# A fused state-space and ternary feed-forward layer on eight cores: the last chunk of tokens scanned in two halves

**Profile.** How to read it: one execution, slowest core, us unless ns; L and a number is a source line. 1 busy time by engine, 2 the same in 40 slices (tenths; PEclk the granted TensorE clock), 3 DMA queues, 4 the chain that set the end, 5 groups by cost and what they waited for, 6 DMA issues and landing times.

```text
span 2525.8 us, 33874 instructions; the slowest of 8 cores (2461.3 to 2525.8 us)
## 1 busy us (share of the span) xinstructions
PE 1896.2 (75%) x8822; PEld 874.5 (35%) x8822; DVE 1877.7 (74%) x2048; ACT 1485.9 (59%) x2441; POOL 1321.4 (52%) x1118
## 2 busy tenths in 40 slices
PE   6253675656578777677898888888967888786987
PEld 3021332222134333233444344434423434342433
DVE  1293795969898867677988989889799898954430
ACT  3283797859565688677445577784445666410530
POOL 1163675747666554345666566666665666740000
PEclk9586897877689988788999999999979999898999
DMA  9999999998896488877675536565645373557577
GB/s 154 215 240 132 259 258 238 204 217 248 253 276 183 147 241 227 221 248 191 185 237 168 173 113 161 157 155 162 211 144 162 107 177 107 142 184 245 186 191 194
DMA packets 418554, 487.10 MB, mean 193 GB/s; under 512 B 275936, under 2 KB 321376, under 8 KB 417888
## 3 DMA queue, kind: packets, MB, share of 16 engines
q1 hardware_dynamic: 415072, 463.83, 65.6%
q0 software_dynamic: 3296, 21.10, 6.5%
HBM read 389.43 MB, written 99.75 MB: 194 GB/s over the span
## 4 chain that ended last, share of the span: by engine, by line
PE 32%; DVE 18%; DMA 18%; ACT 10%; issue 9%; SPq 8%; DVEq 4%; POOL 1%; ACTq 0%; another core or an unknown queue 0%; POOLq 0%
PE ps L1447 10%; DVE H_t L1325 10%; PE ps L1468 7%; PE u_ps L1494 3%; ACT a_t L1000 3%; PE ps L1398 3%; PE y_ps L1479 3%; PE ps L1457 3%; DMA xt<-x 3%; DMA w_s<-wv 2%; DMA sz_s<-szev 2%; PE ps L1414 2%; ACT L1104 2%; SPq L677 2%; SPq L823 1%
## 5 line engine op out<-in xcount | busy, mean ns | idle before, releaser
L967 POOL TENSOR_TENSOR hc<-H_t,Cb 128x512 bf16<-128x512 f32 x1024 | 1227.3, 1205 | 808.3 <-DVE H_t L1325 802.5
L1325 DVE TENSOR_TENSOR_SCAN H_t<-a_t,h_state,u_ps 128x512 f32<-128x512 f32 x1024 | 1253.2, 1264 | 147.2 <-PE u_ps L1494 90.9
L1000 ACT ACTIVATE a_t<-dtb,A_all 128x512 f32<-128x512 bf16 x1024 | 680.1, 712 | 171.1 <-DVE H_t L1325 170.4
L1447 PE MATMUL ps<-wF,xqF 128*128 128x512 fp8e4 x2048 | 512.4, 402 | 111.4 <-ACT gu L1051 73.6
L1494 PE MATMUL u_ps<-diag,wT 128*128 128x256 bf16 x2048 | 341.6, 294 | 298.3 <-DVE H_t L1325 284.6
L1479 PE MATMUL y_ps<-hc,ident 128*128 128x512 bf16 x1024 | 334.8, 411 | 80.5 <-POOL hc L967 62.7
L1494 PEld LDWEIGHTS u_ps<-diag,wT 128*128 128x128 bf16 x2048 | 198.8, 103 | 507.0 <-issue 416.5
L1447 PEld LDWEIGHTS ps<-wF,xqF 128*128 128x128 bf16 x2048 | 204.8, 102 | 362.0 <-issue 166.9
L1414 PE MATMUL ps<-xnF,wI 128*128 128x512 bf16 x768 | 202.0, 412 | 67.4 <-ACT szev L1045 54.9
L1468 PE MATMUL ps<-wF,q2F 128*128 128x512 fp8e4 x1024 | 243.5, 391 | 11.1 <-DVE xt L1243 6.7
L1398 PE MATMUL ps<-xs,wF 128*128 128x512 bf16 x1024 | 249.3, 388 | 0.8 <-ACT xs L1030 0.8
(11 more groups left out here) (94 smaller groups left out, 1253.8 us busy)
## 6 DMA issues: line engine op xcount, KB each, us to landing
wF<-wq_s SPq DMA_DIRECT2D x192, 512.0 KB, 4.4
pf<-w_g SPq DMA_DIRECT2D x64, 512.0 KB, 9.0
pf<-w_u SPq DMA_DIRECT2D x64, 512.0 KB, 7.6
wF<-wout_s SPq DMA_DIRECT2D x64, 512.0 KB, 5.4
wF<-wdt_s SPq DMA_DIRECT2D x62, 512.0 KB, 4.9
wI<-win_s SPq DMA_DIRECT2D x112, 256.0 KB, 6.0
xt<-w_d SPq DMA_DIRECT2D x43, 512.0 KB, 5.5
q_s<-gu SPq DMA_DIRECT2D x16, 1024.0 KB, 7.4
```

The source lines that it names most:

```text
L967: gp.tensor_tensor(blk(hc, t % RC), blk(H_t, t % RH), blk(Cb, t % N), ALU.mult).then_inc(s_hc, 1)
L1000: sc.activation(blk(a_t, tau % RA), blk(dtb, k % 3), ACTF.Exp, scale=A_all[:, tau % SL:tau % SL + 1]).then_inc(s_exp, 1)
L1325: ve.tensor_tensor_scan(blk(H_t, tau % RH), blk(a_t, tau % RA), u_tile(tau), h_state[:, at:at + 1], ALU.mult, ALU.add).then_inc(s_scan, 1)
L1447: m = te.matmul(b0[:, :], xqF[:, at:at + 128], blk(wt, k), start=(k == 0), stop=(k == DC - 1))
```

**Timings so far.**

- median of 3 runs: 2517.3 us (2511.75 to 2602.37)
- the profiled execution: 2527.37 us, span of its slowest core 2525.8 us
- spans of the cores: 2461.3 to 2525.8 us
- busy shares: TensorE 75%, VectorE 74%, ScalarE 59%, GpSimd 52%
- mean granted TensorE clock: 0.88 of full speed
- HBM traffic: 389.43 MB read, 99.75 MB written

**Reference program.**

```
x = x + attn(layernorm(x));  x = x + ffn(layernorm(x))

attn: x_ssm, z = split(x @ W_in.T)                  # 2048 channels each
      B, C = x_ssm @ W_B.T, x_ssm @ W_C.T           # 16 states
      dt = softplus(x_ssm @ W_dt.T + b_dt)
      h[t] = exp(dt[t] * A) * h[t-1] + dt[t] * B[t] * x_ssm[t]
      y = (sum over states of C[t] * h[t] + x_ssm * D) * silu(z)
      out = (y @ W_out.T) * sigmoid(output_gate)
ffn:  silu(q(x) @ tern(w_gate).T) * (q(x) @ tern(w_up).T), then q(...) @ tern(w_down).T
      # q: 8-bit rounding by the row's largest value; tern: weights rounded to -1, 0, 1 times a scale
```

**Change tried.** The scan of the last chunk becomes two segments of 256 tokens, each with its own 256 scans; all the work of these scans (decays, input, product with C, sum, gate, `dt`) has width 256, and the `dt` weights are loaded once for each segment. The first segment has beside it the feed-forward of the third chunk, at much the same rate per slot as the whole chunk had it. The second segment has beside it the last quarter of the third chunk's down projection, and the output projection and gate/up projections of the first 256 tokens of the last chunk. After the scans remain the down projection of these tokens and the whole feed-forward of the last 256. Parts of `u_ps` that scans of 256 leave free become two more banks in these segments, and after the scans there are eight. The last pass of the second layer norm, in all chunks, is made by ScalarE in place of VectorE. The tiles of the last 256 tokens are loaded as soon as the scans end, into the place of `a_t`, and their sums stay there to the end.

```diff
 SL = EC * N
-END = NCH * SL
+
+SEG = [(0, 0, CH), (1, 0, CH), (2, 0, CH), (3, 0, CH // 2), (3, CH // 2, CH // 2)]
+NSEG = len(SEG)
+END = NSEG * SL
+TAIL = (4 * NCH - 2, 4 * NCH - 1)
...
+        if ch < 4:
+            ffn += (o_parts(p, 0) + o_parts(p, 1) + gu_parts(p, 0) + gu_parts(p, 1)
+                    + d_parts(p, 0))
+        else:
+            ffn += o_parts(p, 0) + gu_parts(p, 0)
+        if ch == 3:
+            nf = [6, 6, 6, 6, 0, 8, 8, 8, 8, 8, 8, 8, 8, 8, 8, 8]
+        elif ch == 4:
+            nf = [6, 6, 6, 6, 0, 0, 4, 4, 4, 4, 4, 4, 4, 4, 0, 0]
...
+    out = [(END + i, q) for i, q in enumerate(d_parts(p, 0))]
+    out += [(END + 20 + i, q) for i, q in enumerate(o_parts(p, 1))]
+    out += [(END + 66 + i, q) for i, q in enumerate(gu_parts(p, 1))]
+    out += [(END + 118 + i, q) for i, q in enumerate(d_parts(p, 1))]
...
+BANKS = 8
...
-_free = [(-10**6, None)] * BANKS
+_free = ([(-10**6, None)] * 3 + [(3 * SL + 3, ("scans", 3 * SL))] * 2
+         + [(END + 6, ("sums",))] + [(END + 3, ("scans", END))] * 2)
...
-                _t2 = _t + 1 + 4 * i
+                if 4 * _p + 2 * _h + i not in TAIL:
+                    put("sp", _t + 1 + i, "x1store", _p, 2 * _h + i)
+                _t2 = _t + 1 + 5 * i
...
+                put("act", _t2 + 7, "ln2d", _p, 2 * _h + i)
+                put("sp", _t2 + 9, "iqstore", _p, 2 * _h + i)
+            put("sp", _t + 17, "iqturn", _p, _h)
     elif _key[0] == "d":
...
+for _tg in TAIL:
+    put("sp", END + 2, "tailload", _tg)
...
+    ps += [u_ps[:, 512:1024], u_ps[:, 1536:2048], y_ps[:, :], u_ps[:, 0:512],
+           u_ps[:, 1024:1536]]
...
+        at = tau // 2 % 2 * 1024
+        pair = u_ps[:, at:at + 2 * SEG[tau // SL][2]]
...
+        def tail_load(tg):
+            sp.wait_ge(s_scan, END)
+            sp.dma_start(out=sum_tile("o", tg), in_=x_in[tg * 128:tg * 128 + 128, :]
+                         ).then_inc(s_tail[tg - TAIL[0]], 16)
...
+        def ln2_integers(p, b):
+
+            tg = 4 * p + b
+            n = NBUSE["ln2d", tg]
+            sc.wait_ge(s_lnq, tg + 1)
+            sc.wait_ge(s_nbst[n % 2], nb_value(n - 2))
+            sc.activation(blk(nb, n % 2, D), xc[:, :], ACTF.Identity, bias=cst[:, 2:3]
+                          ).then_inc(s_ln2, 1)
...
-            n = NBUSE["ln2c", 4 * p + b]
             ve.drain()
             ve.tensor_scalar(xc[:, :], xc[:, :], lnc[:, 3:4], MAGIC,
-                             ALU.mult, ALU.add)
-            nb_free(n)
-            ve.drain()
-            ve.tensor_scalar_add(blk(nb, n % 2, D), xc[:, :], -MAGIC)
-            ve.drain().then_inc(s_ln2, 1)
+                             ALU.mult, ALU.add).then_inc(s_lnq, 1)
...
+            at, width = tau % SL, SEG[tau // SL][2]
+            ve.tensor_tensor_scan(blk(H_t, tau % RH)[:, 0:width],
+                                  blk(a_t, tau % RA)[:, 0:width], u_tile(tau),
...
+            for b in range(width // 128):
                 at = j % 2 * 1024 + b * 256
-                dg = (b * 8 + j % 8) * 256
+                dg = ((t0 // 128 + b) * 8 + j % 8) * 256
```

More of the change, by code:

```diff
@@ L54, in xz_parts, with dt_parts @@
             + [(("z", ch, c), 0) for c in range(EC)])
-def dt_parts(ch, c):
-    return [(("dt", ch, c), s) for s in range(2)]
+def dt_parts(g, c):
+    return [(("dt", g, c), s) for s in range(2 if SEG[g][2] == CH else 1)]
 def stage_parts(ch):
@@ L122 @@
                                    ((0, 88), (1, 164), (2, SL + 150))]]
-for _ch in range(NCH):
+for _ch in range(NSEG):
     for _all, _more in zip(STREAMS, stage_parts(_ch)):
@@ L284 @@
     XT += [("o", 4 * _p + i, _t + i, 0) for i in range(2)]
-    XT += [("o", 4 * _p + 2 + i, _o1 + 5 + 4 * i, 0) for i in range(2)]
+    if _p < NCH - 1:
+        XT += [("o", 4 * _p + 2 + i, _o1 + 5 + 5 * i, 0) for i in range(2)]
     _t = EVICT["u", _p, 7, 1][1] + 4
@@ L290 @@
     _t = EVICT["d", _p, 0, 1][1] + 3
-    XT += [("d", 4 * _p + 2 + i, _t + i, 0) for i in range(2)]
+    if _p < NCH - 1:
+        XT += [("d", 4 * _p + 2 + i, _t + i, 0) for i in range(2)]
 XUSE = {(k, tg): i for i, (k, tg, _, _) in enumerate(XT)}
@@ L353 @@
 NB = sorted([(t, "n", w[1]) for t, ws in AT["dve"].items() for w in ws if w[0] == "ln1"]
-            + [(t, w[0], 4 * w[1] + w[2]) for t, ws in AT["dve"].items() for w in ws
-               if w[0] == "ln2c"])
+            + [(t, w[0], 4 * w[1] + w[2]) for t, ws in AT["act"].items() for w in ws
+               if w[0] == "ln2d"])
 def nb_value(n):
@@ L367 @@
     w for t in sorted(AT["dve"]) for w in AT["dve"][t] if w[0] == "stat")}
-for _p in range(NCH):
+for _p in range(NSEG):
     for _g in range(4):
@@ L373 @@
         put("sp", _t, "yload", _p, _g)
-for _k in range(NCH * EC):
+for _k in range(NSEG * EC):
     put("dve", _k * N + N + 3, "yev", _k)
@@ L564, in build_program @@
     y_ps = base.enter_context(nc.psum_tensor("y_ps", [128, CH], F32))
-    ps = [base.enter_context(nc.psum_tensor(f"ps{i}", [128, CH], F32))
-          for i in range(BANKS)]
+    ps = [base.enter_context(nc.psum_tensor(f"ps{i}", [128, CH], F32)) for i in range(3)]
+    ps += [u_ps[:, 512:1024], u_ps[:, 1536:2048], y_ps[:, :], u_ps[:, 0:512],
+           u_ps[:, 1024:1536]]
     sem = nc.alloc_semaphore
@@ L581, in build_program @@
     s_ybr = sem("ybr_in")
+    s_tail = sems("tail", 2)
     s_xl, s_x1st, s_outst = sems("xl", 2), sems("x1st", 2), sems("outst", 2)
     s_var, s_rstd = sem("var"), sem("rstd")
-    s_ln1, s_ln2, s_xc, s_nbst = sem("ln1"), sem("ln2"), sem("xc"), sems("nbst", 2)
+    s_ln1, s_ln2, s_xc, s_lnq, s_nbst = (
+        sem("ln1"), sem("ln2"), sem("xc"), sem("lnq"), sems("nbst", 2))
     s_xnF, s_xqF = sem("xnF_in"), sem("xqF_in")
@@ L613, in xn_tile, with sum_tile @@
         return blk(xt, XUSE["n", tg] % 2, D)
+    def sum_tile(kind, tg):
+        if tg in TAIL:
+            return blk(a_t, tg - TAIL[0], D)
+        return blk(xt, XUSE[kind, tg] % 2, D)
     def pbuf(i):
@@ L769, in y_store, with y_load @@
             sp.wait_ge(s_yb, k + 1)
-            sp.dma_start(out=yb_s[k // EC, k % EC], in_=blk(yb, k % 2)
+            ch, t0, w = SEG[k // EC]
+            sp.dma_start(out=yb_s[ch, k % EC, :, t0:t0 + w], in_=blk(yb, k % 2)[:, 0:w]
                          ).then_inc(s_ybst[k % 2], 16)
-        def y_load(p, g):
+        def y_load(seg, g):
+            ch, t0, w = SEG[seg]
             if g == 0:
-                if p > 0:
-                    sp.wait_ge(s_part, part_value(("d", p - 1, 0, 1)))
+                if t0 > 0:
+                    sp.wait_ge(s_part, part_value(("d", ch - 1, 1, 1)))
+                elif seg > 0:
+                    sp.wait_ge(s_part, part_value(("d", ch - 1, 0, 1)))
             for s in s_ybst:
-                sp.wait_ge(s, 16 * (p * 8 + 2 * g + 2))
-            sp.dma_start(out=ybr[:, 4 * g * CH:(4 * g + 4) * CH]
+                sp.wait_ge(s, 16 * (seg * 8 + 2 * g + 2))
+            dst = ybt if t0 > 0 else ybr
+            sp.dma_start(out=dst[:, 4 * g * w:(4 * g + 4) * w]
                          .rearrange("e (c t) -> e c t", c=4),
-                         in_=yb_s[p, 4 * g:4 * g + 4].rearrange("c e t -> e c t")
-                         ).then_inc(s_ybr, 16)
+                         in_=yb_s[ch, 4 * g:4 * g + 4, :, t0:t0 + w]
+                         .rearrange("c e t -> e c t")).then_inc(s_ybr, 16)
         def x1_store(p, b):
@@ L877, in sync_program @@
                     x_load(*w[1:])
+                elif w[0] == "tailload":
+                    tail_load(w[1])
                 elif w[0] == "wxstore":
@@ L993, in carry @@
                 src = H_t[:, r * CH:(r + 2) * CH].rearrange("p (n t) -> p n t", n=2)
-                sc.copy(h_state[:, at:at + 2], src[:, :, CH - 1]).then_inc(s_exp, 1)
+                last = SEG[tau // SL][2] - 1
+                sc.copy(h_state[:, at:at + 2], src[:, :, last]).then_inc(s_exp, 1)
         def decay(tau):
@@ L1096, in scalar_program @@
                     rstd(*w[1:])
+                elif w[0] == "ln2d":
+                    ln2_integers(*w[1:])
                 elif w[0] == "abs":
@@ L1200, in evict @@
                 k = ch * EC + c
-                x = blk(xs, ch % 2 * EC + c)
+                chunk, t0, width = SEG[ch]
+                x = blk(xs, chunk % 2 * EC + c)[:, t0:t0 + width]
+                dt = blk(dtb, k % 3)[:, 0:width]
                 ve.wait_ge(s_soft, 3 * k + 3)
-                ve.scalar_tensor_tensor(blk(dtb, k % 3), src[:, :], bdt[:, c:c + 1],
-                                        spt[:, :], ALU.add, ALU.max
+                ve.scalar_tensor_tensor(dt, src[:, 0:width], bdt[:, c:c + 1],
+                                        spt[:, 0:width], ALU.add, ALU.max
                                         ).then_inc(s_dveev, 1)
@@ L1207, in evict @@
                     ve.wait_ge(s_wst, 16 * k)
-                ve.wait_ge(s_actev, ACT_ORD["x", ch, c])
+                ve.wait_ge(s_actev, ACT_ORD["x", chunk, c])
                 ve.wait_ge(s_dveev, DVE_ORD[key])
```

(43 more changed lines are left out.)

92 lines of the change are left out of this document (46 added, 46 removed).

**Effect.** The kernel now needs 2.4% more time.

The changed kernel takes 2572.06 us (median of 4 runs, 2569.3 the fastest) against 2515.52 us: ratio 1.0237, 95% interval 1.02 to 1.0274. It is slower, by 57 us on the slowest core.

The account below looks back on a forecast made before the run. VectorE's order and waits for TensorE bound the last chunk's scan, a serial chain the stretch behind. Sum: -85 behind, +82 in the scan, a few us off earlier chunks: 2515 us, range 2460 to 2585.

Parts of the forecast that it names:

- What left the stretch behind the scans: Behind the last scan: half the gate/up and output projection and some down projection leave; 203 us stay, 85 us less.
- VectorE's own work in the scan: Last chunk's scan: VectorE's work beside the scans grows from about 432 to 498 us, with half scans at 0.68 us.
- At nine tenths busy that is 553 us: Last chunk's scan: VectorE's 498 us of work at nine tenths busy takes 553 us, 82 us more than 471.
- longer handovers: Rival, last chunk's scan: handovers stay as long, segments take 640 us, 2600 us in all; slower by over 2%: 0.20.
- More banks keep TensorE going but don't shorten VectorE's list: Last chunk's two segments: extra banks gain nothing in the sum; if they let VectorE run without gaps, 2460 us.
- The layer norm's pass: Earlier chunks: layer norm takes a few us off.

**Why the kernel got slower, and where the prediction failed.**

The prediction was no change, 2515 us; the kernel takes 57 us more. Point by point:

**The main cause is the split of the last chunk's scan into two halves.** A part is a run of 8 or 16 matmuls that TensorE takes between those of the scans; a plain block is 16 scans with no parts beside them but their own `dt` matmuls. With the split and nothing else moved forward, the last chunk's scan took 571 us (346 + 225) where it had taken 478, 93 us more. With nothing but 16 parts of the feed-forward beside it, the scan took 340 us in one piece of 512 tokens, and one half of 256 with the same beside it took 225, so that two halves cost about 100 us more than the whole.

**Why a half takes more than half** differs with what stands beside it, and that the two sums above come out alike is in part chance.

- In plain blocks VectorE waits for the others. One took 20.7 us whole and 13.7 us half, 6.7 us more for two halves. Of these, the fixed part of the scans is 16 x (2 x 0.65 - 1.19) = 1.8 us and that of three other VectorE operations 0.5 us. The rest is waiting, 4.1 us for two half blocks: 0.89 us in each behind the `dt` matmuls and 1.17 us for ScalarE's softplus, where the whole block had no such wait.
- In the first half's blocks with eight gate and up parts TensorE is full: it is busy 19.31 of 19.50 us and VectorE 16.80. In the kernel before such a block had taken 30.55 us, with 26.54 us of TensorE and 26.41 of VectorE. With a plain half block for the other tokens the two come to 19.50 + 13.7 = 33.2 us, only 2.7 us more than the whole. The change kept the parts at much the old rate per slot, and a slot now scans half as many tokens, so all of that feed-forward work stands beside half as much scanning.
- Of the other blocks, some 9 us are the 16 parts that stand beside the second half and some 14 us of the first half the late load of a gate's block (347 us, and 333 with the load earlier). The rest of the 93 us isn't divided up here.
- In the second half with the moved work, table loads and again the gate's load add to the waits (below).

No run took the two waits of the plain block away, or spread the parts otherwise over the halves; these sizes are read from the traces.

**The chain of sums that ends on both sides.** With the split and nothing else moved, the last chunk was 93 us longer and the stretch behind the scans went from 285 to 251 us. Moving the output projection and gate and up of the first 256 tokens beside the second half then added 77 us there and took 62 us behind. The first three chunks gave back 20 to 25 us. On the medians of the cores that is 93 - 33 + 77 - 62 - 26 = 49 us, before rounding; the slowest core shows 57.

**What left the stretch behind the scans** was put at 85 us less and measured 96 less (285 to 189). This step was right.

**VectorE's own work in the scan** was put at 498 us and measured 504. This step was right too: half scans were put at 0.68 us, and 256 of them kept VectorE busy for 174.4 us, which is 0.68 us each (0.73 in the records, which overlap).

**The step that failed** was "At nine tenths busy that is 553 us": VectorE's work was divided by the busy share that it had beside scans of 512 tokens. VectorE was busy 78% of the time, and the halves took 648 us. With half the scan, the table loads and the DMA issues are as long as before, the `dt` matmuls come in runs of as many columns as before (16 of 256 for 8 of 512), and the buffers between the engines hold half the time. And the prediction counted VectorE's work alone: TensorE's 391 us of busy time in the last chunk's scan became 511, of which 295 fell into the 343 us of the first half. In the bare scan VectorE was busy 332.6 of 340 us with the chunk whole, and 187.9 of 223 in a half. The prediction did name longer handovers as the strongest way to another end, with 640 us for the two halves; it gave that end, 2600 us, too small a chance, and did not name a full TensorE.

**Three more waits of this sort were isolated.** The load of the gate's block, asked for 2 slots ahead of a block's end, stood behind 10.45 us of transposes in SyncE's order; asked for 24 slots earlier, it gave 25 us over both halves. The loads of ScalarE's function table (1.28 us each, in pairs round every SiLU) delay the decays; with a ReLU instead of the SiLU the second half was 16 us shorter, and its blocks with gate and up parts came from 17.7 to 19.3 us each to 16.2, of which VectorE was busy 14.3. And "More banks keep TensorE going but don't shorten VectorE's list" was true and beside the point, since TensorE set the pace there: with three banks instead of five the first half took 22 us more, and VectorE waited 35.0 us for products instead of 5.9.

**The layer norm's pass** was put at a few us. Alone it made the kernel 13 us faster (ratio 0.9948, 0.9924 to 0.9971). This gain hides a part of the loss.

What stays open: how much of the loss would go if the `dt` matmuls came in two runs, if the parts were spread evenly over the halves, and if the gate's load and the table loads were mended together.

**What to carry to other kernels.**

Before a recurrence is cut into shorter pieces, measure a plain block at both widths: here half the width took 0.66 of the time, and no work filled in beside it made up for that. A busy share read at one width needn't hold at another (90% became 78% here); what the other engines do per block has to fit into the time that the buffers hold, and that time halves with the width. Leads and rates counted in slots keep their length in time only as long as the slot does: work laid in at the old rate per slot filled TensorE for 19.31 of 19.50 us, and a load asked for 2 slots ahead came too late.

**What the runs showed of the hardware.**

The scan has a steep slope and a fixed part: 1250 ns for 512 tokens and 726 ns for 256 in the plain blocks, so 2.05 ns for each element and about 200 ns besides in the records; back to back the fixed part shrinks to 0.65 - (1.19 - 0.65) = 0.11 us. The sum's eviction beside it has half the slope (714 and 456 ns, 1.01 ns for each element) and the same 200 ns. The Trainium skill, "DVE: opcode table, instruction layouts, handler registers and perf-mode slots", section "6. Datapath and trigger behaviour", says that the built-in scan runs at half throughput because its result is fed back to an earlier stage; the trace agrees with the half, 2.05 against 1.01 ns, and can't show the reason.

The Trainium skill, "VectorE: DVE Perf Modes", section "The TRN2 errata — SBUF-src ops pay a fixed extra latency per instruction", advises tiles of at least 512 elements, since many small ones each pay the fixed part. The trace agrees in kind, with 200 ns in each record and 0.11 us back to back, but only 1.8 of the 6.7 us that two half blocks cost more came from the scans' fixed part.

A table load took 1283 ns in every one of these kernels, which is the figure of the Trainium skill, "ScalarE: Activation LUTs", section "What ACT_TABLE_LOAD costs". That page adds a drain of about 1380 ns to each switch of set; the trace doesn't agree in this. ScalarE's timeline in the changed kernel, round one pair of loads:

```profile
2287.89 1.28 ACT L1168 ACT_TABLE_LOAD   x1
2289.18 1.27 ACT L1104 ACTIVATE gu<-ps,sgam 128x512 bf16<-128x512 f32 x2
2290.47 1.28 ACT L1172 ACT_TABLE_LOAD   x1
2291.76 2.50 ACT L1052 ACTIVATE a_t<-dtb,A_all 128x256 f32<-128x256 bf16 x6
```

The SiLU began 0.01 us after the first load had ended, and the next decay 0.01 us after the second.

Two DMA transposes kept SyncE's issue for 10.45 us at the end of the changed kernel's second half, and what stood behind them in its order waited, the load of a gate's block included.
